# The unit step of one slot in each pass, moved from VectorE to GpSimd

**Trace summary.** The page is one execution under the profiler, slowest core; times in us unless marked ns, Lnnn a source line. Parts: engine busy times, 40 slices in busy tenths (PEclk is TensorE's granted clock), DMA queues, the critical chain, the costliest instruction groups (busy, mean ns, idle before and its releaser), DMA issues.

```text
span 300.6 us, 11251 instructions; the slowest of 8 cores (292.5 to 300.6 us)
## 1 busy us (share of the span) xinstructions
PE 242.7 (81%) x4876; PEld 152.5 (51%) x4880; DVE 205.8 (68%) x416; ACT 182.2 (61%) x352; POOL 135.3 (45%) x114
## 2 busy tenths in 40 slices
PE   5868977978896986788869797795987988868895
PEld 1635431446863563544646555464454664526763
DVE  1497538986668759587696785953758868587524
ACT  2455536784485686576765766764567675793264
POOL 4330576997017705908439181490451808190000
PEclk9575599998597899997999989996699999995799
DMA  5995000002400211024220502215022000400000
GB/s 141 343 323 187 2 1 2 1 5 88 126 2 4 70 17 63 2 53 161 74 75 9 207 2 74 77 8 206 0 75 76 2 4 2 133 17 2 4 2 13
DMA packets 14096, 19.95 MB, mean 66 GB/s; under 512 B 1696, under 2 KB 10464, under 8 KB 13920
## 3 DMA queue, kind: packets, MB, share of 16 engines
q1 hardware_dynamic: 13760, 19.07, 20.3%
q10 hardware_dynamic: 288, 0.17, 0.2%
HBM read 19.14 MB, written 0.10 MB: 64 GB/s over the span
## 4 chain that ended last, share of the span: by engine, by line
PE 44%; issue 18%; DVE 14%; POOL 13%; ACT 10%; DMA 2%; DVEq 0%; POOLq 0%; ACTq 0%
PE ps L733 9%; POOL by_cos L562 6%; PE ps L823 5%; PE ps L859 5%; PE ps L801 5%; PE ps L750 4%; POOL by_sin L571 4%; PE ps L774 3%; DVE xmax L1143 3%; ACT qkT L1034 2%; PE ps L667 2%; ACT L1076 2%; DMA in_a<-pack_a 2%; PE ps L877 2%; PE ps L766 1%
## 5 line engine op out<-in xcount | busy, mean ns | idle before, releaser
L562 POOL TENSOR_TENSOR by_cos<-raw,rot_cos 128x512 f32<-128x512 f32 x41 | 52.2, 1282 | 105.0 <-ACT raw L995 104.9
L733 PE MATMUL ps<-w_qkv,xs 128*32 128x512 f32 (+1 forms) x656 | 69.6, 540 | 12.7 <-DVE xs L1347 6.8
L571 POOL TENSOR_TENSOR by_sin<-by_sin,by_cos 128x512 f32<-128x512 f32 x41 | 52.0, 1282 | 5.3 <-DVE by_sin L1259 3.5
L995 ACT COPY raw<-ps 128x512 f32<-128x512 f32 x41 | 23.9, 584 | 24.1 <-PE ps L733 24.0
L733 PEld LDWEIGHTS ps<-w_qkv,xs 128*32 128x32 f32 x656 | 18.1, 114 | 38.4 <-issue 22.6
L1259 DVE TENSOR_TENSOR by_sin<-ps,rot_sin 128x512 f32<-128x512 f32 x41 | 27.5, 681 | 10.8 <-ACT raw L995 10.2
L1034 ACT COPY qkT<-ps 128x512 f32<-128x512 f32 x41 | 23.3, 586 | 17.2 <-PE ps L750 17.1
L1268 DVE SCALAR_TENSOR_TENSOR by_sin<-ps,by_sin 128x512 f32<-128x512 f32 x41 | 26.8, 686 | 7.0 <-ACT ps L1024 4.5
L750 PE MATMUL ps<-in_a,by_sin 128*128 128x128 f32 x164 | 26.4, 298 | 6.0 <-DVE by_sin L1268 4.5
L801 PEld LDWEIGHTS ps<-raw,v_row 32*64 32x64 f32 x1664 | 20.7, 150 | 18.5 <-DVE raw L1303 16.6
L801 PE MATMUL ps<-raw,v_row 32*64 32x64 f32 (+1 forms) x1664 | 22.4, 250 | 9.0 <-DVE raw L1303 7.7
(11 more groups left out here) (125 smaller groups left out, 385.2 us busy)
## 6 DMA issues: line engine op xcount, KB each, us to landing
w_qkv<-Wqkv SPq DMA_DIRECT2D x18, 512.0 KB, 6.3
w_o<-Wo SPq DMA_DIRECT2D x6, 512.0 KB, 3.9
in_c<-pack_c SPq DMA_DIRECT2D x1, 2048.0 KB, 14.6
w<-W SPq DMA_DIRECT2D x6, 341.0 KB, 3.1
w<-W SPq DMA_DIRECT2D x6, 192.0 KB, 4.0
in_w<-pack_w SPq DMA_DIRECT2D x1, 384.0 KB, 8.2
in_a<-pack_a SPq DMA_DIRECT2D x1, 320.0 KB, 5.0
in_w<-pack_w SPq DMA_DIRECT2D x1, 256.0 KB, 7.3
```

The lines of the kernel that those rows point to most:

```text
L562: nc.gpsimd.tensor_tensor(by_cos[:, slot].rearrange("p (k h d) -> p k h d", k=2, d=HDIM), raw[:, slot].rearrange("p (k h d) -> p k h d", k ...
L571: nc.gpsimd.tensor_tensor(by_sin[:, slot], by_sin[:, slot], by_cos[:, slot], ALU.add).then_inc(rot_done.sem, 1)
L733: mm = nc.tensor.matmul(ps[WIN * q:WIN * q + WIN, FILL[n % 2], width * i:width * i + width], xs[:, WIN * slot:WIN * slot + WIN], weights[: ...
```

**Timings so far.**

- time, median of 3: 300.69 us (300.59 to 303.12)
- the profiled execution: 302.33 us; span of its slowest core 300.6 us
- spans of the 8 cores: 292.5 to 300.6 us
- TensorE busy: 242.7 us, 81%
- VectorE busy: 205.8 us, 68%
- ScalarE busy: 182.2 us, 61%
- GpSimd busy: 135.3 us, 45%
- chain that ended last: PE 44%, issue 18%, DVE 14%, POOL 13%, ACT 10%

**Computes.**

```python
def l2norm(t):
    return t / jnp.maximum(jnp.linalg.norm(t, axis=-1, keepdims=True), 1e-12)

def attn_layer(x, Wqkv, qs, ksc, Wo):
    q, k, v = jnp.split(x @ Wqkv, 3, -1)          # 16 heads of 64
    ...
    q = l2norm(q) * qs
    k = l2norm(k) * ksc
    q = q * cos * scale + rotate_half(q) * sin * scale
    k = k * cos * inv + rotate_half(k) * sin * inv
    out = local_attention(q, k, v)                # windows of 32, keys of two windows
    return out @ Wo

for i in range(6):
    x = attn_layer(shift_tokens(x), ...) + x
    x = ffn_layer(shift_tokens(x), ...) + x       # layer norm, a * gelu(gate), down
```

**Change tried.** The unit step of each pass's first slot is done on GpSimd, out of a copy of the inverse norms in SBUF that ScalarE computes with one more exponential. GpSimd does it with two instructions, first the bound by 1e12 on the 8 inverse norms, then the product. VectorE keeps the other slots. The first turn of a pass waits for GpSimd's step, the others for VectorE's. The new step stands in GpSimd's list at the time that the first slot had in VectorE's.

```diff
+    if name == "unit":
+        return len(FILLED[at]) - 1
...
+    "unit_first": [[7.19], [7.92], [20.622], [14.414], [7.7], [9.997], [8.826], [7.627], [7.627], [8.307], [8.826], [9.714], [8.487]],
...
+            def unit_first(at, _):
+
+                slot = FILLED[at][0]
+                wait(pool, rot_done, at, 0)
+                wait(pool, first_inv_done, at)
+                first = first_inv[:, SET[at]]
+                nc.gpsimd.tensor_scalar(first, first, 1e12, None, ALU.min)                    .then_inc(bounded.sem, 1)
+                wait(pool, bounded, at)
+                by_head = by_sin[:, slot].rearrange("p (h d) -> p h d", d=HDIM)
+                nc.gpsimd.tensor_tensor(by_head, by_head, head_rows(first, HDIM), ALU.mult).then_inc(first_done.sem, 1)
...
             def turn_qk(at, part):
 
                 slot = FILLED[at][part]
-                wait(pe, qk_done, at, part)
+                if part == 0:
+                    wait(pe, first_done, at)
+                else:
+                    wait(pe, qk_done, at, part - 1)
...
                 wait(act, log_done, at)
+                nc.scalar.activation(first_inv[:, SET[at]], log_norm2[:, SET[at], 0:8], ACT.Exp, scale=-0.5).then_inc(first_inv_done.sem, 1)
...
             def unit(at, part):
 
-                slot, col = FILLED[at][part], T_INV + 8 * part
-                wait(dve, rot_done, at, part)
+                slot, col = FILLED[at][part + 1], T_INV + 8 * (part + 1)
+                wait(dve, rot_done, at, part + 1)
                 wait(dve, inv_done, at)
```

More of the change, by code:

```diff
@@ L97, in fill_items @@
     return [("qk", [slot]) for slot in FILLED[at]] + [("v", slots) for slots in value_items(at)]
-BY_SLOT = ["take", "square", "square_sums", "cosines", "sines", "rotate", "unit", "turn_qk", "copy_qkT"]
+BY_SLOT = ["take", "square", "square_sums", "cosines", "sines", "rotate", "turn_qk", "copy_qkT"]
 BY_GROUP = ["inverse_norms"]
@@ L156 @@
                     [2.49, 3.87, 6.399]],
-    "unit": [[7.19, 7.88], [7.92, 11.065, 11.755], [20.622, 21.312, 22.552],
[3 rows of a table removed]
+    "unit_first": [[7.19], [7.92], [20.622], [14.414], [7.7], [9.997], [8.826], [7.627], [7.627], [8.307], [8.826], [9.714], [8.487]],
+    "unit": [[7.88], [11.065, 11.755], [21.312, 22.552], [15.104, 15.794, 16.484, 17.174], [9.09, 10.47], [10.687, 11.377, 12.13], [9.516, 10.206], [8.316, 9.56], [8.316, 9.56], [8.997, 9.7], [9.516, 10.206], [10.844, 11.534], [9.177, 9.867]],
     "turn_qk": [[7.93, 8.62], [10.349, 12.015, 12.615], [21.843, 22.444, 23.444],
@@ L274, in build @@
         tgate = sb("tgate", [P, 2])
+        first_inv = sb("first_inv", [P, 2, 8])
         in_c = sb("in_c", [P, C_END])
@@ L415, in build @@
         rot_done, qk_done = signal("rot_done", "rotate"), signal("qk_done", "unit")
+        first_done, bounded = signal("first_done", "unit_first"), signal("bounded", "unit_first")
+        first_inv_done = signal("first_inv_done", "inverse_norms")
         qkT_mm, qkT_out = signal("qkT_mm", "turn_qk"), signal("qkT_out", "copy_qkT")
@@ L571, in rotate @@
                 nc.gpsimd.tensor_tensor(by_sin[:, slot], by_sin[:, slot], by_cos[:, slot], ALU.add).then_inc(rot_done.sem, 1)
-            run({"tables": tables, "cosines": cosines, "rotate": rotate})
+            def unit_first(at, _):
[7 more added lines that the diff above has]
+                nc.gpsimd.tensor_tensor(by_head, by_head, head_rows(first, HDIM), ALU.mult).then_inc(first_done.sem, 1)
+            run({"tables": tables, "cosines": cosines, "rotate": rotate, "unit_first": unit_first})
         @block.tensor
```

**Estimate beforehand.** The prediction took a latency chain through GpSimd's sum, unit step, turn, copy and scores as the bound. Its pass terms summed to 18.7 us, of which about 10 us was counted, giving 311 us, range 304 to 318.

**After the run.** The edit cost 6.4% of the run time.

| | before | after |
|---|---|---|
| time, median of 4 runs each | 301.90 us | 321.12 us |
| range | 300.59 to 303.69 | 318.77 to 322.29 |
| ratio, with its 95% interval | | 1.0641 (1.056 to 1.0721) |
| the profiled execution | 302.33 us | 320.16 us |
| median span of the cores, by die | 295.0 and 295.3 us | 315.3 and 317.0 us |

The kernel became 19.2 us slower. GpSimd's share of the chain that ended last went from 13% to 25%, although its busy share moved only from 45% to 47%.

A forecast was written before the change was run, and what follows sets the result against it.

The forecast's parts named there:

- Two ways into the path: Rotary stages: scores about 1.6 us late behind GpSimd's delayed third sum, or turns 1.8 to 2.1 us late where step last.
- The sum over the passes: Lateness of the rotary stages, all passes together: 5 x 1.5 + 1.0 + 4 x 1.8 + 3 x 1.0 = 18.7 us.
- the three passes of layer 0: Passes where GpSimd has no gaps, claimed to lose about 1 us each.
- The product and bound: GpSimd's new step: product taken at its sum's 1.282 us, bound of 8 columns near a 0.15 us fill.
- the discount: On the 18.7 us: TensorE idles 19% and two passes overlap, so a good half lands, about 10 us.
- VectorE's relief: Thirteen unit steps of 0.686 us leave VectorE, 8.9 us in all, counted within the about 10 us.
- ScalarE's extra exponential: On ScalarE, thirteen more exponentials of about 0.19 us each.

**Why the direction was right and the size wrong.**

The kernel took 321.1 us instead of 301.9, 19.2 us more (ratio 1.064, 1.056 to 1.072). The forecast was 311 us with a range of 304 to 318: right in direction, but about half of the size. Passes are named (layer, group) here; a stretch is the time from the logarithm of a pass's norms on ScalarE to the start of its scores on TensorE, averaged over the eight cores.

**The main cause.** Every pass's scores now wait for one more step of GpSimd between the inverse norms and the scores. It takes 1.36 us (0.24 for the bound, 1.04 for the product, and the gap between them), where VectorE needed 0.69 us beside GpSimd's sums. That time lies on the path in ten of the 13 passes, whose stretches grew by 1.2 to 2.4 us each (0.2 to 0.3 in the other three), and the passes add up. With GpSimd's product cut to 16 of its 512 columns, and so from 1.04 to 0.22 us, which is 10.7 us over 13 passes, the kernel took 310.2 us instead of 320.7: 10.5 us came back. It isn't that the two engines slow each other down: GpSimd's sum took 1.28 us before and 1.27 after, VectorE's unit step 0.69 and 0.69.

**Two ways into the path, as forecast.** First, in seven passes later sums stand behind the new step in GpSimd's list. With the same step added to the kernel before, on a spare tile, so that VectorE still scales every slot and no turn waits for GpSimd's result, the kernel took 313.0 us, 11.4 more than without it; the passes with sums behind the step lost 0.4 to 2.5 us each, those with the step last 0.4 at most. Second, where the step is last, the turns wait for it, since the first turn needs it and the others stand behind the first: after the change (2,2) lost 1.8 us and (5,2) 2.2 us, and 0.0 and 0.1 with the spare tile. This second part, 7 to 8 us, is known by subtraction alone.

**The sum over the passes** came to 18.7 us in the forecast, and the stretches from the norms to the scores grew by 17.6 us together. That they agree so well is in part luck, as single terms missed to both sides: (1,2) was put at 1.0 and lost 2.2, (5,1) was put at 1.8 and lost 0.3, and the three passes of layer 0 were put at 1.0 each and lost 0.2, 2.4 and 0.2. In (3,1) the first turn was put 1.9 us late and came 1.1 late, counted from the logarithm (1.28 us behind it before, 2.38 after). The product and bound were put at 1.43 us and took 1.28 plus a gap of 0.08, since a product with 8 broadcast factors is shorter (1.04) than GpSimd's sum of two full tiles (1.27).

**The step that failed** was the discount: the forecast said that not all of it lands, because TensorE idles 19% and two passes overlap, and counted a good half, about 10 us, with VectorE's relief in it. Neither reason holds. All of the sum landed: the stretches grew by 17.6 us and the time by 19.2. TensorE's idle time took up none of it but grew itself, from 57.9 us (19%) to 73.2 us (23%) on the slowest core. The last scores started 20.0 us later (average of the cores; 18.4 when the changed kernel was run again). Part of the 2.4 us beyond the stretches comes in layer 0, where GpSimd has no gaps and the slip grows from 3.1 us at the scores of (0,1) to 5.1 us at the norms of (0,2). TensorE's own work also took longer after the change, 241.8 us against 237.0 (average of the cores), at a mean granted clock of 0.888 against 0.909. How much of that lies on the path wasn't tried and stays open.

**Why overlap hides nothing** is read from the traces and wasn't tried by an experiment of its own. In a pass such as (3,1), in TensorE's list, the variance of the neighbouring pass stands behind the third turn; its feed-forward layer stands behind the scores; its output feeds the projections of the next pass, whose turns stand in front of the feed-forward of this one. So two overlapping passes take turns on one path. The chain of waits of the kernel after goes along such links twice (start us, us, what):

```profile
194.39 1.28 POOL by_sin L574
195.69 0.70 DVE by_sin L1286
196.44 0.67 PE ps L767 x4
...
198.28 1.08 PE ps L791 x71
...
200.25 0.80 PE ps L876 x6
201.06 0.79 ACT gelu L1090 x3
...
204.14 0.96 DVE row_sum L1307
...
206.27 0.68 DVE by_sin L1277
...
213.47 1.28 POOL by_sin L574
214.77 0.70 DVE by_sin L1286
215.51 0.66 PE ps L767 x4
...
217.46 1.05 PE ps L791 x69
...
219.32 1.41 PE ps L876 x12
220.75 0.76 DVE gelu L1358 x3
...
223.20 1.11 PE ps L747 x8
...
225.00 1.28 POOL by_cos L565
```

The last sum of (3,1) leads to its last unit step, turn, scores and the neighbour's feed-forward. From there the chain comes to (3,2) by way of (3,1)'s softmax on VectorE (204.14), and 19 us after the first one the same links follow for (3,2). Behind these it goes through the feed-forward (219.32), the next pass's projection (223.20) and its cosines on GpSimd (225.00), the path just described. Pass (5,1) is the contrast. There the neighbour's variance is ahead of the turns in the list, and feed-forward work stands between them:

```profile
272.43 0.46 PE L864 MATMUL ps<-centred,mean 128*128 128x96 f32 x2 [0.34 <-ACT centred L1083]
...
274.27 0.66 PE L767 MATMUL ps<-in_a,by_sin 128*128 128x128 f32 x4 [0.81 <-POOL by_sin L585]
274.76 1.36 PE L876 MATMUL ps<-ffn_in,w 128*128 128x96 f32 x12
...
275.96 0.60 PE L767 MATMUL ps<-in_a,by_sin 128*128 128x128 f32 x4
```

The first turn waited 0.81 us for GpSimd, and the second stood behind the feed-forward, whose own input was ready on VectorE only at 274.31. This pass lost 0.3 us.

**VectorE's relief** was worth little. VectorE was idle 20.5 us ahead of the unit steps left on it, mostly for GpSimd's sums, against 7.0 us before ahead of all of them. With 9.0 us of the same work given back to VectorE in the changed kernel, on a spare tile, it took 322.6 us instead of 320.7. The intervals don't separate this difference from none, and it is about a fifth of the work.

**ScalarE's extra exponential**, 0.21 us thirteen times, counted for almost nothing: alone in the kernel before it gave 301.2 us against 301.6, and the stretches grew by 1.1 us in all.

**GpSimd's rate.** The Trainium skill's GPSIMD Engine Reference, section "Engine selection", puts elementwise arithmetic with two inputs at about twice VectorE's time on GpSimd. This case's trace agrees for products of full 128x512 tiles, where GpSimd's with the cosines took 1.28 us and VectorE's with the sines 0.68, 1.9 times as long. For the moved step it is less, 1.04 us for the product against 0.69, or 1.5 times; with the bound it is 1.28 us.

**What to carry to other kernels.**

An engine that is 45% busy may have no room where the work is put. Look at what stands behind the new instruction in that engine's own list, and at who waits for its result, in each stage by itself. Before counting on overlap to hide a delay, follow two stages along the chain; if the neighbour's work stands behind the delayed one in a shared engine's list, and feeds the next stage, the stages are likely in series, and the delay can count in full though the engines have idle time, as it did here. Ask of the relieved engine, too, whether the others wait for it: here 9.0 us of work given back to VectorE cost about 2 us or less, as it mostly had time for them.

**What the hardware showed beyond what was expected.**

GpSimd's product of a 128x512 tile with 8 factors, each broadcast over 64 columns, took 1.042 us, and its sum of two full 128x512 tiles 1.274 us in the same kernel. With 16 columns the product took 0.219 us, so the other 496 cost 0.823 us, 1.66 ns each. The bound of 8 columns, at 0.237 us, was longer than the 0.15 us of the fill of 32 columns from which it was estimated, though the sum of step, gap and product came out shorter than assumed.
